# A gated graph network on one core: the recurrent stage in lockstep with 512-column products, relation and value in one product, and a low part moved to GpSimd

### What does this kernel compute?

```python
def _L1_gnn_ref(neuron_states, adjacency, Wq, Wk, Wv):
    q = jnp.einsum('bnd,ed->bne', neuron_states, Wq)
    k = jnp.einsum('bnd,ed->bne', neuron_states, Wk)
    v = jnp.einsum('bnd,ed->bne', neuron_states, Wv)
    rel = jnp.einsum('bnd,bmd->bnm', q, k)
    rel = adjacency.T[None, :, :] * rel
    rel = rel / jnp.linalg.norm(rel, axis=2, keepdims=True)
    return jnp.einsum('bnm,bmd->bnd', rel, v)
...
def _L3_gnn_ref(x, in_mat, out_mat, w3_w, w3_b, u3_w, u3_b, w4_w, w4_b, w5_w, w5_b, u5_w, u5_b):
    h = x
    for _ in range(T):          # T = 3
        a_in = jnp.einsum('nm,bmd->bnd', in_mat, h)
        a_out = jnp.einsum('nm,bmd->bnd', out_mat, h)
        av = jnp.concatenate([a_in, a_out], axis=-1)
        z = jax.nn.sigmoid(_lin(av, w3_w, w3_b) + _lin(h, u3_w, u3_b))
        r = jax.nn.sigmoid(_lin(av, w4_w, w4_b) + _lin(h, u3_w, u3_b))
        hv = jnp.tanh(_lin(av, w5_w, w5_b) + _lin(r * h, u5_w, u5_b))
        h = (1.0 - z) * h + z * hv
    return h
...
x = _layernorm(x + _L0_gnn_ref(x, L0_gnn_W, L0_gnn_a, L0_gnn_beta, adj), axis=-1)
x = _layernorm(x + _L1_gnn_ref(x, adj, L1_gnn_Wq, L1_gnn_Wk, L1_gnn_Wv), axis=-1)
x = _layernorm(x + _L2_gnn_ref(x, adj, L2_gnn_weight, L2_gnn_bias), axis=-1)
x = _layernorm(x + _L3_gnn_ref(x, adj, adj, ...), axis=-1)
```

### What was edited?

- The GRU takes both graphs of a pair in one step. Its buffers hold a half of the features (i = 0, 1) of both graphs side by side, 512 columns, and gates and candidate are matmuls of 512 columns; the weights are loaded once for both graphs. The candidate is summed in the aggregate's bank. Products are cut into parts that need only one half of their right side, or only its high part. The aggregate stays at 256 columns.
- The state is held doubled, so that the new state is `-0.5 * ((tz - 1) * hT) + (tz + 1) * hv`, in which the first bracket needs no candidate; the weights are halved accordingly, and the norm behind the GRU takes four times epsilon.
- Relation and value of L1 have the same left side; their right sides stand side by side in one buffer (`yv`), and one product of 512 columns makes both, in a front of two banks per graph.
- The low part of the transposed state (`hT_lo`) and the small steps of the norms (`-mean`, the slope's product) are made by GpSimd instead of VectorE; the tanh of gates and candidate, and the steps of the state, take 512 elements of one half.
- The order of every engine's steps is new, and the GRU runs two turns behind L0 instead of one to two; the loop bodies of ScalarE and VectorE begin one turn later.

The diff, cut to its core:

```diff
--- before.py
+++ after.py
@@ -71,15 +71,17 @@
...
-            return [ctx.enter_context(nc.psum_tensor(f"{name}{b}", [P, 512], F32)) for b in range(BG)]
-
-        pF, pA, pR, pH = banks("front"), banks("aggregate"), banks("gates"), banks("candidate")
+        def banks(name, columns=512):
+            return [ctx.enter_context(nc.psum_tensor(f"{name}{b}", [P, columns], F32)) for b in range(BG)]
+
+        pF, pA, pR = banks("front", 1024), banks("aggregate"), banks("gates")
...
         R, SQ = E, E2
         XB = HB
 
 
-        X3 = both("X3", [P, NT, D])
-        XR = both("XR", [P, NT, D])
-        hN = both_split("hN", [P, NT, D])
-        hT = both("hT", [P, DT, N])
-        hTs = both_split("hTs", [P, DT, N])
-        aT = both_split("aT", [P, DT, N])
-        tr2 = sb("tr", [P, BG, DT, N])
-        tz2 = sb("tz", [P, BG, DT, N])
-        rh2 = sb("rh", [P, BG, DT, N])
-        tr, tz, rh = [[t[:, b, :, :] for b in range(BG)] for t in (tr2, tz2, rh2)]
-        rhs = both_split("rhs", [P, DT, N])
-        hv = both("hv", [P, DT, N])
-        YO = both("YO", [P, NT, D])
-
-
-        w3_s, w4_s, w5_s = [t[:, :, :, :].rearrange("p b t n -> p (b t n)").rearrange("p (k c) -> p k c", k=DT)
-                            for t in (tr2, tz2, rh2)]
...
+        wv_copy = [yv[1][part][:, :, N:N + D] for part in range(2)]
         matrix = dict(zip(MATRICES, (adjT, gqk, wv, u3, w4, w34, w5, u5)))
-        matrix_bank = dict(zip(MATRICES, (pA[0], pR[0], pR[1], pH[0], pH[1], pA[0], pA[1], pR[0])))
+        matrix_bank = dict(zip(MATRICES, (pA[0][:, :], pR[0][:, :], pR[1][:, :], pF[0][:, 512:1024], pF[1][:, 512:1024],
+                                          pA[0][:, :], pA[1][:, :], pR[0][:, :])))
+        halved = dict(u3=0.5, w4=0.5, w34=0.5, w5=0.5, u5=0.25)
...
+        def halves(t):
+            return t.rearrange("p (a b) -> p a b", a=2)
 
...
+            def weighted(o, w, i, ks, right, start, stop):
+
+                return passes(o, [cut(w, k, i * P, i * P + P) for k in ks], [cut(right, k, 0, BG * N) for k in ks],
+                              start, stop)
...
-            def l1_rel(g, b):
-                s = f[b]
+            def l1_rel_and_v(g, b):
+                s = f[b]
+                first(pe, g, c["matrix_lo"], made("w4"))
                 pe.wait_ge(s["part_hi"], parted(g, "yT"))
                 pe.wait_ge(s["part_lo"], parted(g, "yT"))
-                product(pF[b], xT[b], yT[b], N).then_inc(s["front_psum"], 1)
-
-            def l1_v(g, b):
-                s = f[b]
-                first(pe, g, c["matrix_lo"], made("wv"))
-                pe.wait_ge(s["rel_masked"], g + 1)
-                product(pF[b], xT[b], wv, D).then_inc(s["front_psum"], 1)
+                for i in range(NT):
+                    mm = passes(pF[b][:, i * 512:i * 512 + 512], [cut(xT[b], k, i * P, i * P + P) for k in range(DT)],
+                                [cut(yv[b], k, 0, N + D) for k in range(DT)], True, True)
+                mm.then_inc(s["front_psum"], 1)
 
...
-            def x3_to_T(g, b):
-                s = f[b]
+            def x3_to_T(g, i):
                 first(pe, g, c["matrix_lo"], made("u5"))
-                pe.wait_ge(s["x3_ready"], 2 * g + 2)
-                once(pe, s["yo_ready"], g)
-                transpose_tiles(pA[b], X3[b]).then_inc(s["x3T_psum"], 1)
-
-            def aggregate(g, b, t, adj):
-                s = f[b]
-                pe.wait_ge(s["hN_hi"], 3 * g + t + 1)
-                pe.wait_ge(s["hN_lo"], 3 * g + t + 1)
-                pe.wait_ge(s["hT_copied"], g + 1)
...
-            def gate_u3(g, b, t):
-                s = f[b]
-                pe.wait_ge(s["hT_hi"], 3 * g + t + 1)
-                pe.wait_ge(s["hT_lo"], 3 * g + t + 1)
-                once(pe, s["z_ready"], 2 * (3 * g + t))
-                product(pR[b], u3, hTs[b], N, True, False)
-
-            def gate_r(g, b, t):
-                s = f[b]
-                pe.wait_ge(s["a_hi"], 3 * g + t + 1)
-                pe.wait_ge(s["a_lo"], 3 * g + t + 1)
-                product(pR[b], w4, aT[b], N, False, True).then_inc(s["r_psum"], 1)
-
-            def candidate_a(g, b, t):
-                s = f[b]
-                pe.wait_ge(s["a_hi"], 3 * g + t + 1)
-                pe.wait_ge(s["a_lo"], 3 * g + t + 1)
-                once(pe, s["hv_ready"], 2 * (3 * g + t))
...
-            def candidate_rh(g, b, t):
-                s = f[b]
-                pe.wait_ge(s["rh_hi"], 3 * g + t + 1)
-                pe.wait_ge(s["rh_lo"], 3 * g + t + 1)
-                product(pH[b], u5, rhs[b], N, False, True).then_inc(s["hv_psum"], 1)
-
-            def h_to_N(g, b, t):
-                s = f[b]
-                pe.wait_ge(s["h_new"], 3 * g + t + 1)
-                transpose_tiles(pA[b], hT[b]).then_inc(s["hN_psum"], 1)
+                for b in range(BG):
+                    pe.wait_ge(f[b]["x3_ready"], 2 * g + 2)
+                once(pe, h[i]["yo_ready"], g)
+                for q in range(BG * NT):
+                    mm = pe.transpose(pA[i][:, q * P:q * P + P], XH[:, q, i * P:i * P + P], ident[:, :])
+                mm.then_inc(h[i]["x3T_psum"], 1)
+
+            def aggregate(g, t, i, adj):
+                pe.wait_ge(h[i]["hN_hi"], 3 * g + t + 1)
+                pe.wait_ge(h[i]["hN_lo"], 3 * g + t + 1)
+                pe.wait_ge(h[i]["hT_taken"], g + 1)
+                for b in range(BG):
+                    mm = passes(pA[i][:, b * N:b * N + N],
+                                [(hN[0][:, i, b * NT + k, :], hN[1][:, i, b * NT + k, :]) for k in range(NT)],
+                                [cut(adj, k, 0, N) for k in range(NT)], b == 0, True)
+                mm.then_inc(h[i]["a_psum"], 1)
+
+            def gate_u3_hi(g, t):
+
+                pe.wait_ge(l["hT_hi"], 3 * g + t + 1)
+                for i in range(DT):
+                    once(pe, h[i]["z_ready"], 3 * g + t)
+                    for k in range(DT):
+                        for w in range(2):
+                            pe.matmul(pR[i][:, :], u3[w][:, k, i * P:i * P + P], hTs[0][:, k, :],
+                                      start=k == 0 and w == 0, stop=False, skip_group_check=True)
+
+            def gate_u3_lo(g, t):
+                pe.wait_ge(l["hT_lo"], 3 * g + t + 1)
+                for i in range(DT):
+                    for k in range(DT):
+                        pe.matmul(pR[i][:, :], u3[0][:, k, i * P:i * P + P], hTs[1][:, k, :], start=False, stop=False,
+                                  skip_group_check=True)
+
+            def gate_r_both(g, t):
+                pe.wait_ge(h[0]["a_hi"], 3 * g + t + 1)
+                pe.wait_ge(h[0]["a_lo"], 3 * g + t + 1)
+                for i in range(DT):
+                    weighted(pR[i][:, :], w4, i, (0,), aT, False, False)
+
+            def gate_r(g, t, i):
+                pe.wait_ge(h[1]["a_hi"], 3 * g + t + 1)
+                pe.wait_ge(h[1]["a_lo"], 3 * g + t + 1)
+                weighted(pR[i][:, :], w4, i, (1,), aT, False, True).then_inc(h[i]["r_psum"], 1)
+
+            def candidate_a(g, t):
+                for i in range(DT):
+                    pe.wait_ge(h[i]["a_hi"], 3 * g + t + 1)
+                    pe.wait_ge(h[i]["a_lo"], 3 * g + t + 1)
+                for i in range(DT):
+                    weighted(pA[i][:, :], w5, i, (0, 1), aT, True, False)
+
+            def gate_z(g, t, i):
+                pe.wait_ge(h[i]["r_ready"], 3 * g + t + 1)
+                weighted(pR[i][:, :], w34, i, (0, 1), aT, False, True).then_inc(h[i]["z_psum"], 1)
+
+            def candidate_rh_both(g, t):
+                pe.wait_ge(h[0]["rh_hi"], 3 * g + t + 1)
+                pe.wait_ge(h[0]["rh_lo"], 3 * g + t + 1)
+                for i in range(DT):
+                    weighted(pA[i][:, :], u5, i, (0,), rhs, False, False)
+
+            def candidate_rh(g, t, i):
+                pe.wait_ge(h[1]["rh_hi"], 3 * g + t + 1)
+                pe.wait_ge(h[1]["rh_lo"], 3 * g + t + 1)
+                weighted(pA[i][:, :], u5, i, (1,), rhs, False, True).then_inc(h[i]["hv_psum"], 1)
+
+            def h_to_N(g, t, i):
+                pe.wait_ge(h[i]["h_new"], 3 * g + t + 1)
+                for q in range(BG * NT):
+                    mm = pe.transpose(pA[i][:, q * P:q * P + P], hT[:, i, q * P:q * P + P], ident[:, :])
+                mm.then_inc(h[i]["hN_psum"], 1)
...
-                def merged(turn, *lags):
...
+                def merged(turn):
...
                     def at(lag, step, *which):
-                        if lag in lags:
-                            step(turn - lag, *which)
-
-                    at(2, candidate_a, 1, 1)
-                    at(1, l1_rel, 1)
+                        step(turn - lag, *which)
+
+                    at(2, x3_to_T, 0)
+                    at(1, l1_turn_rel, 0)
+                    at(2, x3_to_T, 1)
+                    at(2, aggregate, 0, 0, adj)
+                    at(2, aggregate, 0, 1, adj)
+                    at(1, l1_out, 0)
```

(281 more changed lines are left out.)

997 lines of the change are left out of this document (438 added, 559 removed).

### Where does the old version spend its time?

The page is one execution under the profiler, slowest core; times in us unless marked ns, Lnnn a source line. Parts: engine busy times, 40 slices in busy tenths (PEclk is TensorE's granted clock), DMA queues, the critical chain, the costliest instruction groups (busy, mean ns, idle before and its releaser), DMA issues.

```text
span 1322.4 us, 29203 instructions
## 1 busy us (share of the span) xinstructions
PE 1256.5 (95%) x10473; PEld 1236.5 (94%) x10473; DVE 1088.8 (82%) x2629; ACT 911.3 (69%) x2027; POOL 403.6 (31%) x553
## 2 busy tenths in 40 slices
PE   4579999999999999999999999999999999999996
PEld 3579999999999999999999999999999999999986
DVE  7668888888888888888888888888888888888754
ACT  4466776767677676776767677676767767686654
POOL 1322331423324142332424333242333324233200
PEclk9879999999999999999999999999999999999998
DMA  4000010000001000000100000010000001000000
GB/s 143 17 17 17 17 33 1 33 17 24 24 14 34 0 32 16 24 24 3 44 0 32 16 24 24 0 48 0 32 16 24 24 0 40 8 24 8 17 17 18
DMA packets 27124, 29.86 MB, mean 23 GB/s; under 512 B 3280, under 2 KB 22224, under 8 KB 27088
## 3 DMA queue, kind: packets, MB, share of 16 engines
q1 hardware_dynamic: 27088, 29.37, 6.7%
HBM read 12.59 MB, written 8.39 MB: 16 GB/s over the span
## 4 chain that ended last, share of the span: by engine, by line
PE 58%; issue 19%; DVE 9%; POOL 7%; ACT 5%; SPq 1%; DMA 0%; POOLq 0%; ACTq 0%; DVEq 0%
PE front L319 19%; PE gates L319 17%; PE candidate L319 13%; PE aggregate L319 5%; PE aggregate L338 3%; PE front L338 2%; DVE rh L1250 2%; POOL ln L1463 2%; POOL pt_lo L1451 1%; POOL hs_lo L1451 1%; ACT hv L843 1%; DVE hs_lo L1203 1%; DVE hT L1255 1%; ACT X L749 1%; SPq L230 1%
## 5 line engine op out<-in xcount | busy, mean ns | idle before, releaser
L319 PE MATMUL gates<-aT_hi,w_hi 128*128 128x256 f32 x768 | 219.9, 286 | 8.7 <-DVE aT_lo L1090 8.1
L319 PE MATMUL gates<-aT_lo,w_hi 128*128 128x256 f32 x768 | 214.4, 279 | 0.0
L319 PE MATMUL gates<-aT_hi,w_lo 128*128 128x256 f32 x768 | 214.3, 279 | 0.0
L1461 POOL TENSOR_TENSOR ln<-mv,eps 128x2 f32<-128x2 f32 x128 | 42.7, 334 | 525.2 <-DVE ln L1101 522.0
L319 PEld LDWEIGHTS gates<-aT_hi,w_hi 128*128 128x128 f32 x768 | 144.6, 188 | 13.1 <-ACT aT_hi L678 7.0
L843 ACT ACTIVATE hv<-candidate,bh 128x256 f32<-128x256 f32 x192 | 80.5, 470 | 97.6 <-PE candidate L319 97.6
L319 PEld LDWEIGHTS gates<-aT_lo,w_hi 128*128 128x128 f32 x768 | 144.6, 188 | 0.0
L319 PEld LDWEIGHTS gates<-aT_hi,w_lo 128*128 128x128 f32 x768 | 144.3, 188 | 0.0
L749 ACT ACTIVATE X<-Y,ln 128x256 f32<-128x256 f32 x192 | 105.1, 596 | 46.8 <-POOL ln L1465 45.6
L319 PE MATMUL candidate<-aT_hi,w_hi 128*128 128x256 f32 x384 | 111.2, 289 | 0.4 <-issue 0.3
L825 ACT ACTIVATE tr<-gates,br 128x256 f32<-128x256 f32 x192 | 80.1, 468 | 45.4 <-PE gates L319 44.0
(11 more groups left out here) (189 smaller groups left out, 4674.6 us busy)
## 6 DMA issues: line engine op xcount, KB each, us to landing
X<-in_x_dram SPq DMA_DIRECT2D x32, 256.0 KB, 2.7
XR<-X SPq DMA_DIRECT2D x32, 256.0 KB, 2.3
out_dram<-YO SPq DMA_DIRECT2D x32, 256.0 KB, 2.2
tz<-in_L_gnn_w_w_dram SPq DMA_DIRECT2D x1, 512.0 KB, 7.4
tr<-in_L_gnn_w_w_dram SPq DMA_DIRECT2D x1, 512.0 KB, 7.9
rh<-in_L_gnn_w_w_dram SPq DMA_DIRECT2D x1, 512.0 KB, 8.4
hv<-in_L_gnn_W_dram SPq DMA_DIRECT2D x1, 256.0 KB, 2.8
arow<-in_L_gnn_a_dram SPq DMA_DIRECT2D x2, 128.0 KB, 3.7
```

The costliest lines, as they stand in the source:

```text
L319: mm = pe.matmul(o, l, r, start=start and j == 0, stop=stop and j == len(terms) - 1, skip_group_check=True)
L1461: pool.tensor_tensor(small[:, 0, :], means[:, :, 1], eps[:, :], ALU.add).then_inc(ready, 1)
```

### How long did it take before?

| | us |
|---|---|
| median of 3 runs | 1323.34 |
| span of the profiled execution | 1322.4 |
| TensorE matmul busy | 1256.5 (95%) |
| VectorE busy | 1088.8 (82%) |
| ScalarE busy | 911.3 (69%) |
| GpSimd busy | 403.6 (31%) |
| TensorE instructions | 10473 |

### Did it help?

Change in run time: +1.2%.

| | before | after |
|---|---|---|
| median time, us | 1323.16 | 1338.75 |
| runs, us | 1322.13 to 1325.23 | 1338.58 to 1340.91 |
| ratio to before | | 1.0118, 95% interval 1.0105 to 1.0131 |
| span of the profiled execution, us | 1322.4 | 1336.7 |

What follows compares the result with a forecast made beforehand. The prediction took TensorE to bound the kernel and summed 1323 - 35 - 10 (merged matmuls) + 10 (lockstep at the end) + 7 (steady turns) = 1295 us, range 1262 to 1330.

Steps and rivals of the forecast that it cites:

- the merge: TensorE: pairs of 256-column matmuls become 512-column ones, 3264 fewer with columns unchanged; 35 us less, and 10 us more taken.
- What bounds it: Whole kernel: TensorE bounds it, busy 534.49 of 540.00 us from 700 to 1240 us; VectorE, ScalarE, GpSimd have slack.
- The steady turns: Steady loop: the single state chain adds 7 us idle, as layers of the next pairs fill the gaps.
- The fixed part of a matmul: TensorE's 256-column matmuls: about 10.8 ns of each 117.5 ns is fixed; 3264 fewer matmuls save 35 us.
- 10 us on top: TensorE's merged matmuls: 10 us further gain, taken from about 70 us if wide ones hid their fixed part altogether.
- The lockstep's cost at the end: Last three lone steps: one state chain in place of two adds 3 to 4 us idle each, 10 us.
- GpSimd's part: State's low part, moved from VectorE to GpSimd: about 3.2 us for 1024 elements, while the high part's product runs.
- The way to slower: Loop: front layers can't cover the single chain; 5 us more idle in 16 turns, about 1368 us; slower overall 0.17.

### Why was the prediction wrong?

**Main cause.** The change was to gain by merging 6528 of TensorE's 10473 matmuls into 3264 of twice the width, and that gained about 10 us, while all the rest of the change together (the recurrent stage as one lockstep chain, one turn later, and the new order and shares of the engines) cost about 25 us. With the wide matmuls of the changed kernel cut in two again it took 1349.1 us against 1338.8 us, and the old kernel, with as many matmuls as that, took 1323.7 us beside it. In the sum of the forecast the merge stood at 45 us, so this one term makes up 35 to 39 of the 44 us by which the forecast missed.

**What bounds it: right.** The steady turns are TensorE's before and after (534.49 and 534.05 us busy of 540.00 us). VectorE's busy time fell by 93 us (1088.8 to 995.5) and ScalarE's by 50 us (911.3 to 861.0) over the span, and a turn still takes 77.9 us, against 77.8 us before.

**The fixed part of a matmul: the step that failed.** The prediction divided 256 columns by 2.4 GHz (106.7 ns), found 117.5 ns between starts, and called the 10.8 ns between them fixed, 35 us for 3264 merged matmuls, with 10 us on top. A fixed part must stay fixed when the width or the clock changes, and the difference does neither. At full clock 512 columns take 232 ns, so the excess over 213.3 ns is 19 ns: it nearly doubles with the width. At half clock it is gone, as the old kernel's own timeline could have shown (start, duration; granted clock at half from 39.3 to 49.5 us):

```profile
45.03 0.42 PE L319 MATMUL front<-xT_lo,gqk_hi 128*128 128x256 f32 x1
...
45.25 0.42 PE L319 MATMUL front<-xT_hi,gqk_lo 128*128 128x256 f32 x1
...
46.96 0.41 PE L319 MATMUL front<-xT_lo,gqk_hi 128*128 128x256 f32 x1
```

Nine steps in 1.93 us; all but the first (219 ns) are 213 or 214 ns, which is 256 / 1.2 GHz. So at full clock these matmuls cost about 0.45 ns a column, where 2.4 GHz would give 0.417, and a small part per matmul: 2 to 4 ns by the start distances, 3.2 ns by the run in which the wide ones were cut. The 45 us of the sum were 6.5 us by distances and 10.4 us by that run. The Trainium skill, page "TensorE: Matmul & The Clock Gate", section "Wait — 56ns, not 53.3ns?", puts the start distance of streamed matmuls at exactly N/1.2 GHz at the lower clock and at N/2.4 GHz plus about 2.5 ns at the upper. The trace agrees at the lower clock (213 ns). At the upper it agrees on the small fixed part, which by that rule would be worth an estimated 8 us here, but not on the level: 117 and 232 ns measured, against 109 and 216 ns by the rule, and the measurement decides.

**The lockstep's cost at the end: right in sum, by luck in its parts.** Ten microseconds were put down, as 3 to 4 us more idle time in each of the three steps in which only the last pair's recurrent stage is left. Waiting (what a matmul's start distance holds beyond 109, 117 or 232 ns for 128, 256 or 512 columns) grew by 10.2 us from turn 15 on, from 21.6 to 31.8 us. But the waits of TensorE that the timeline lists in the last pair's three steps sum to 6.5 us, and to 6.6 us before: nothing was added there. What grew lies around them. At the last state of the pair before TensorE waits 4.6 us, where the old kernel has the last pair's first step beside it and lists no wait. From the last matmul's start to the end it is 9.9 us, against 8.3 us. The granted clock is at half for 10.2 us, against 3.4 us, which costs an estimated 1.8 us more by the start distances there. And about 2 us were added before 1240 us.

Putting the old kernel's last pair into lockstep and wholly behind the pair before it, with no other change, made it 10.9 us slower, all of it in that stage. TensorE then waits 3.1 us in each of the three steps between the candidate and the transposed state, where the old kernel, with gates of the other graph in between, waits 0.7 and 0.3 us and only at the last state 3.1 us. So this order costs the end about as much as the changed kernel loses; which part of it does so in the changed kernel is not shown. With the last pair's transposes of the changed kernel reading the recurrent stage's input in place of the new state, so that they start 1.6 us earlier, it took 1340.0 us, no less than before: the low part behind them still stood behind the four steps of the new state in VectorE's queue.

**The steady turns: nearly right.** 7 us were put down and 5.7 us of waiting were added over turns 2 to 14 (27.7 to 33.4 us).

**The start: left out.** Up to turn 2, 5.6 us of waiting were added. An estimated 2.7 us of them are half clock, by the start distances there (it was granted for 30.7 us from the first matmuls to 90 us, where the old kernel had 27.3 us). No run here separates what in the new order causes it, nor what adds the 5.7 us of the steady turns.

**GpSimd's part: right that it is hidden, and no worth was given to it.** Its low part takes 2.4 us for 1024 elements, not 3.2 us. With that work back on VectorE, right behind the other low part, the changed kernel took 1355.1 us, 16.4 us more: a turn takes 79.05 us in place of 77.94, as the norm behind L1 comes late and L2's aggregate waits for it. Other places in VectorE's order were not tried. Beside the wide matmuls it is the one part of the change that a run shows to help, in this order.

**The sum with the right term.** 1323 - 6.5 + 10.2 + 5.7 + 5.6 = 1338 us. These terms are read from the two traces, so the sum shows that little is left over, not why each term has its size. The way to slower that the prediction named, 5 us of waiting in each turn, did not come: a turn takes 77.9 us as before. The loss lay in the end, which the prediction had priced, in the start, which it had not, and in a gain that was not there to pay for them.

### What carries over to other kernels?

Before pricing a merge of matmuls, read the distance of starts at two widths, or at two clocks: what scales with either is a rate and stays when the instructions go. One lockstep chain of two items needs other work beside it at every link; in a steady loop the other layers give that work, but at the written-out end nothing does. Its price has to be read over the whole end: here the last pair's own steps waited 6.5 us in both kernels, and the added 10 us lay at the pair before, behind the last matmul, in the lower clock and in turn 15. And a wait that is taken away for one engine only pays if the next step isn't queued behind the same work on another: the transposes that started 1.6 us earlier gained nothing.

### What was not expected of the hardware?

- Products of rounded float32 parts run at 0.45 ns a column at the full granted clock (117 ns for 256, 232 ns for 512 columns), 9% above one column per cycle of 2.4 GHz, and at exactly one per cycle (213 ns for 256) at 1.2 GHz. In the old kernel the median for 256 columns lies between 116.5 and 120 ns in every stretch at full clock; why the rate falls short at full clock is not shown by any run.
- TensorE's busy shares told nothing of the change: matmul busy stayed at 95% and weight load busy fell from 94% to 81%, while the kernel got 1.2% slower. The Trainium skill, page "Perfetto Trace Analysis", section "Identifying the Most-Contended Engine", calls matmul busy time a bad measure of the distance to the limit, as pipelined matmuls distort it, and names the share of peak arithmetic and the share of weight loads instead. Here the first holds. The share of weight loads fell by 13 points, while the merge, which takes 3264 of 10473 loads away, was worth 10 us of 1349 (0.8%).
